# Attention over sorted edges: the products that bring run ends to their nodes get their operands exchanged, with a ScalarE copy and one small product behind them

## What was changed

`best_of` took the one-hot matrix as the loaded operand and the run ends (4 x heads columns) as the streamed one, four products for a step. Now `hand_over` loads the run ends and streams the one-hot matrix, 128 columns, with the four products adding into one tile of 16 x heads rows; `ends` is laid out so that each of the four falls into its own rows, with zeros elsewhere. ScalarE copies this tile to SBUF (`hand_out`, behind the weighing of rows), and a new `best_of` of one product with the identity turns it back to nodes by rows. `hand_over` runs four steps ahead, so `ends`, the one-hot matrix and the terms are made one step earlier than before; six one-hot buffers stand in place of four and three buffers for sums in place of four. The unread products fall from four to two for a step. In VectorE's interleaved chains `top_of` now goes ahead of `gap_of`.

```diff
+    EH, HOT, SUMS = GROUP * 4 * H, 6, 3
-        onehot = sb("onehot", [P, 4, GROUP * P])
+        onehot = sb("onehot", [P, HOT, GROUP * P])
-        ends = sb("ends", [P, 2, GROUP, 4, H])
+        ends = sb("ends", [P, 2, 5 * EH])
+        by_end = sb("by_end", [EH, 2, P])
...
+            def hand_out(j):
+                act.wait_ge(handed, j + 1)
+                if j >= 2:
+                    act.wait_ge(maxed, j - 1)
+                act.copy(by_end[:, j % 2, :], handed_ps[j % 2][0:EH, 0:P]).then_inc(handed_out, 1)
...
-            for j in range(-4, STEPS):
+            for j in range(-5, STEPS):
                 if exists(j):
                     weigh(j)
+                if exists(j + 3):
+                    hand_out(j + 3)
                 if exists(j + 1):
                     factor_of(j + 1)
-                if exists(j + 4):
-                    terms_of(j + 4)
+                if exists(j + 5):
+                    terms_of(j + 5)
...
-            def best_of(j):
-                pe.wait_ge(onehots, j + 1)
-                pe.wait_ge(ends_made, j + 1)
-                if j >= 2:
-                    pe.wait_ge(bests, j - 1)
-                for k in range(GROUP):
-                    ins = pe.matmul(best_ps[j % 2][:, cols(k, 4 * H)], onehot[:, j % 4, cols(k, P)],
-                                    ends[:, j % 2, k, :, :].rearrange("p q h -> p (q h)"), start=True, stop=True)
-                ins.then_inc(maxed, 1)
...
-            for j in range(-3, STEPS):
+            def hand_over(j):
+
+                pe.wait_ge(onehots, j + 1)
+                pe.wait_ge(ends_made, j + 1)
+                if j >= 2:
+                    pe.wait_ge(handed_out, j - 1)
+                for k in range(GROUP):
+                    ins = pe.matmul(handed_ps[j % 2][0:EH, 0:P], ends[:, j % 2, cols(k, EH)],
+                                    onehot[:, j % HOT, cols(k, P)], start=(k == 0), stop=(k == GROUP - 1))
+                ins.then_inc(handed, 1)
+
+            def best_of(j):
+                pe.wait_ge(handed_out, j + 1)
+                if j >= 2:
+                    pe.wait_ge(bests, j - 1)
+                pe.matmul(best_ps[(j + 1) % 2][:, 0:EH], by_end[:, j % 2, :], mem.ident[0:EH, 0:EH], start=True, stop=True
+                          ).then_inc(maxed, 1)
+
+            for j in range(-4, STEPS):
                 if exists(j):
                     sum_of(j)
                 if exists(j + 2):
                     look_up(j + 2)
-                stream(STREAMED // 2)
                 if exists(j + 3):
                     best_of(j + 3)
-                stream(STREAMED // 2)
+                stream(1)
+                if exists(j + 4):
+                    hand_over(j + 4)
+                stream(1)
...
-                chains = [(gap_of, j + 1, 4), (top_of, j + 2, 6), (end_of, j + 3, 4)]
+                chains = [(top_of, j + 2, 6), (gap_of, j + 1, 4), (end_of, j + 4, 4)]
...
-                if exists(j + 3):
-                    onehot_of(j + 3)
+                if exists(j + 4):
+                    onehot_of(j + 4)
```

More of the change, by code:

```diff
@@ L1684, in _ @@
             over_pairs(dve, step)
-STREAMED = 4
 class Attention:
@@ L1928, in attend @@
         weighed = sb("weighed", [P, 2, GROUP, H, C + 1])
-        small_ps = [ph.psum(f"small_ps{u}", [P, 512]) for u in range(2)]
+        small_ps, handed_ps = ([ph.psum(f"{x}{u}", [P, 512]) for u in range(2)] for x in ("small_ps", "handed_ps"))
         best_ps, look_ps = ([small_ps[u][:, cols(x, 256)] for u in range(2)] for x in range(2))
+        sums_ps = [ph.psum(f"sums_ps{u}", [P, 512]) for u in range(SUMS)]
         spare_ps = ph.psum("spare_ps", [P, 512])
-        sums_ps = [ph.psum(f"sums_ps{u}", [P, 512]) for u in range(4)]
         landed = [sem(f"landed{r}") for r in range(DEEP)]
         key_loaded = [sem(f"key_loaded{r}") for r in range(DEEP)]
-        (cleared, arrived, freed, term_ins, dists, hots, rels, onehots, turns, scans, backs, ends_made, maxed,
+        (cleared, arrived, freed, term_ins, dists, hots, rels, onehots, turns, scans, backs, ends_made, handed, handed_out, maxed,
          bests, cands, overs, growns, drops, raised, looked, scores, lows, gaps, cuts, factors, weights,
@@ L1938, in attend @@
             sem(x) for x in ("cleared", "arrived", "freed", "term_ins", "dists", "hots", "rels", "onehots", "turns",
-                             "scans", "backs", "ends_made", "maxed", "bests", "cands", "overs", "growns", "drops",
+                             "scans", "backs", "ends_made", "handed", "handed_out", "maxed", "bests", "cands", "overs", "growns", "drops",
                              "raised", "looked", "scores", "lows", "gaps", "cuts", "factors", "weights",
@@ L2051, in sum_of @@
                 pe.wait_ge(act_weighed, j + 1)
-                if j >= 4:
-                    pe.wait_ge(added, j - 3)
+                if j >= SUMS:
+                    pe.wait_ge(added, j - SUMS + 1)
                 for k in range(GROUP):
-                    ins = pe.matmul(sums_ps[j % 4][:, 0:W], onehot[:, j % 4, cols(k, P)],
+                    ins = pe.matmul(sums_ps[j % SUMS][:, 0:W], onehot[:, j % HOT, cols(k, P)],
                                     weighed[:, j % 2, k, :, :].rearrange("p h c -> p (h c)"),
@@ L2127, in top_of @@
                     dve.wait_ge(maxed, j + 1)
-                    dve.tensor_reduce(best[:, u, :], best_ps[u][:, 0:GROUP * 4 * H].rearrange("p (x h) -> p h x", h=H),
+                    dve.tensor_reduce(best[:, u, :], best_ps[1 - u][:, 0:EH].rearrange("p (x h) -> p h x", h=H),
                                       AX.X, ALU.max).then_inc(bests, 1)
@@ L2169, in end_of @@
                     if j >= 2:
-                        dve.wait_ge(maxed, j - 1)
-                    dve.tensor_tensor(ends[:, u, :, :, :],
+                        dve.wait_ge(handed, j - 1)
+                    dve.tensor_tensor(ends[:, u, :].rearrange("p (k c) -> p k c", k=GROUP)[:, :, 0:4 * H]
+                                      .rearrange("p k (q h) -> p k q h", h=H),
                                       back[:, u, 0:GROUP * H].rearrange("p (k h) -> p k h", h=H).unsqueeze(2)
@@ L2184, in onehot_of @@
                 dve.wait_ge(rels, j + 1)
[L2185 to L2188, removed]
+                if j >= HOT:
+                    dve.wait_ge(products, j - HOT + 1)
+                dve.tensor_tensor(onehot[:, j % HOT, :].rearrange("p (k n) -> p k n", n=P),
                                   mem.iota[:, :].unsqueeze(1).broadcast_to([P, GROUP, P]),
@@ L2208, in add @@
                     dve.wait_ge(products, j + 1)
-                    dve.scalar_tensor_tensor(into, into, factor[:, j % 4, :], sums_ps[j % 4][:, 0:W], ALU.mult, ALU.add
+                    dve.scalar_tensor_tensor(into, into, factor[:, j % 4, :], sums_ps[j % SUMS][:, 0:W], ALU.mult, ALU.add
                                              ).then_inc(added, 1)
@@ L2216, in add @@
                     dve.wait_ge(products, j + 1)
-                    dve.tensor_tensor(into, into, sums_ps[j % 4][:, 0:W], ALU.add).then_inc(added, 1)
+                    dve.tensor_tensor(into, into, sums_ps[j % SUMS][:, 0:W], ALU.add).then_inc(added, 1)
             dve.memset(terms[:, :, :], 0.0).then_inc(cleared, 1)
-            for j in range(-4, STEPS + 1):
+            dve.memset(ends[:, :, :], 0.0).then_inc(cleared, 1)
+            dve.wait_ge(cleared, 2)
+            for j in range(-5, STEPS + 1):
                 if exists(j):
                     weigh(j)
-                if exists(j + 4):
-                    rel_of(j + 4)
-                chains = [(gap_of, j + 1, 4), (top_of, j + 2, 6), (end_of, j + 3, 4)]
+                if exists(j + 5):
+                    rel_of(j + 5)
+                chains = [(top_of, j + 2, 6), (gap_of, j + 1, 4), (end_of, j + 4, 4)]
                 for part in range(6):
```

## The computation

```python
def gat_layer(x, src, dst, W, a_src, a_dst, bias, heads, out_ch):
    n = x.shape[0]
    xW = (x @ W).reshape(n, heads, out_ch)
    alpha_s = jnp.sum(xW * a_src, axis=-1)
    alpha_d = jnp.sum(xW * a_dst, axis=-1)
    e = jax.nn.leaky_relu(alpha_s[src] + alpha_d[dst], SLOPE)
    m = jax.ops.segment_max(e, dst, num_segments=n)
    w = jnp.exp(e - m[dst])
    z = jax.ops.segment_sum(w, dst, num_segments=n)
    alpha = w / z[dst]
    out = jax.ops.segment_sum(xW[src] * alpha[:, :, None], dst, num_segments=n)
    return out.reshape(n, heads * out_ch) + bias
...
h = jax.nn.elu(gat_layer(x, src, dst, W1, a_src1, a_dst1, b1, H, C))
return gat_layer(h, src, dst, W2, a_src2, a_dst2, b2, 1, F_DIM)
```

## Baseline

| | |
|---|---|
| time, median of 3 runs | 10558.67 us (10547.98 to 10565.35) |
| the profiled execution | 10540.21 us |
| its span | 10538.5 us |
| busy over the span: TensorE / its weight loads | 7300.8 us (69%) / 5184.6 us (49%) |
| VectorE, ScalarE, GpSimd | 5132.1 us (49%), 2933.3 us (28%), 6326.3 us (60%) |
| first gather of the first and of the second attention layer | 7674.8 us, 9211.1 us |
| last gather of the first and of the second attention layer | 8972.5 us, 10393.7 us |

### Its profile

The page is one execution under the profiler, slowest core; times in us unless marked ns, Lnnn a source line. Parts: engine busy times, 40 slices in busy tenths (PEclk is TensorE's granted clock), DMA queues, the critical chain, the costliest instruction groups (busy, mean ns, idle before and its releaser), DMA issues. The chain is left out here.

```text
span 10538.5 us, 147001 instructions
## 1 busy us (share of the span) xinstructions
PE 7300.8 (69%) x30834; PEld 5184.6 (49%) x30834; DVE 5132.1 (49%) x19230; ACT 2933.3 (28%) x8312; POOL 6326.3 (60%) x6501
## 2 busy tenths in 40 slices
PE   0770356688566688677745667867888888699996
PEld 0330244443344443466634454334567777477774
DVE  8337122310245410244442345875367777667776
ACT  0220000012000012000023333444467777355553
POOL 4777777767777767777757774011066555076652
PEclk8885688898777888788977788987989999789998
DMA  1220233344455444444433332000144433154443
GB/s 46 100 99 1 63 103 101 101 136 144 148 162 168 143 133 145 133 124 123 127 97 103 100 102 80 14 9 7 43 140 130 119 110 102 43 153 137 128 119 101
DMA packets 640715, 1090.26 MB, mean 103 GB/s; under 512 B 241840, under 2 KB 321744, under 8 KB 638992
## 3 DMA queue, kind: packets, MB, share of 16 engines
q0 software_dynamic: 275968, 646.67, 22.0%
q1 hardware_dynamic: 364048, 435.89, 12.9%
HBM read 863.36 MB, written 218.68 MB: 103 GB/s over the span
## 5 line engine op out<-in xcount | busy, mean ns | idle before, releaser
L865 POOL DMA_INDIRECT rel_sum_rows<-rel_table,packed x2352 | 2352.2, 1000 | 753.8 <-issue 715.6
L908 PE MATMUL rel_sum_sums_ps<-rel_sum_rows,rel_sum_onehot 128*128 x5856 | 1790.8, 465 | 1419.1 <-ACTq L829 1229.4
L908 PEld LDWEIGHTS rel_sum_sums_ps<-rel_sum_rows,rel_sum_onehot 128*128 128x128 f32 x5856 | 1311.8, 233 | 1810.9 <-issue 1592.0
L607 PE MATMUL rel_product_ps<-rel_w,rel_turned 128*128 128x512 f32 (+1 forms) x3000 | 1272.9, 582 | 306.1 <-DVE rel_out L629 156.7
L1979 POOL DMA_INDIRECT x_nodes<-rows,packed x784 | 775.9, 990 | 645.3 <-POOLq L74 237.7
L1979 POOL DMA_INDIRECT x_nodes<-head_rows,packed x784 | 771.5, 984 | 638.1 <-SPq L1971 324.7
L955 DVE TENSOR_TENSOR acc<-acc,rel_sum_sums_ps 128x256 f32 (+1 forms) x732 | 308.1, 421 | 1686.0 <-PE rel_sum_sums_ps L908 1684.9
L607 PEld LDWEIGHTS rel_product_ps<-rel_w,rel_turned 128*128 128x128 f32 x3000 | 589.5, 201 | 951.6 <-issue 631.4
L2055 PE MATMUL attend_sums_ps<-attend_weighed,attend_onehot 128*128 128x260 f32 (+1 forms) x3904 | 1031.1, 411 | 30.2 <-issue 16.9
L668 POOL DMA_INDIRECT slots<-packed,dst_bucket x784 | 783.8, 1000 | 362.7 <-issue 249.3
L865 POOL DMA_INDIRECT mean_sum_rows<-table,packed x784 | 781.3, 996 | 329.5 <-issue 234.0
(11 more groups left out here) (335 smaller groups left out, 11360.4 us busy)
## 6 DMA issues: line engine op xcount, KB each, us to landing
rel_table<-rel_out SPq DMA_DIRECT2D x600, 256.0 KB
x_nodes<-key_rows SPq DMA_DIRECT2D x392, 256.0 KB
rel_sum_key_row<-key_rows SPq DMA_DIRECT2D x196, 256.0 KB
rel_sum_rows<-rel_table,packed POOLq DMA_INDIRECT x2352
rel_sum_erow<-edge_rows SPq DMA_DIRECT2D x196, 132.0 KB
rel_edge_rows<-in_attr SPq DMA_DIRECT2D x98, 256.0 KB
slots<-packed,dst_bucket POOLq DMA_INDIRECT x784, 2.1
edge_rows<-rel_edge_rows,src_bucket POOLq DMA_INDIRECT x784
```

What stands on the lines that cost most here:

```text
L607: ins = pe.matmul(self.product_ps[c][:, 0:n], self.turned[u][:, cols(k, P)], self.w[:, k, c * 512:c * 512 + n], start=(k == 0), stop=(k == 1))
L865: pool.indirect_dma_start(rows[:, n % (DEEP * GROUP), 0:D], None, table, bass.IndirectOffsetOnAxis(at.packed[:, n, 0:1], 0)).then_inc(land ...
L908: ins = pe.matmul(sums_ps[j % 4][:, 0:width], onehot[:, j % HOTS, cols(k, P)], rows[:, bass.ds(first + k, 1), :].rearrange("p a c -> p (a ...
```

## On the chip

Change in run time: -0.29%.

The changed kernel takes 10522.59 us (median of 7 runs, 10513.58 to 10544.0) against 10561.96 us (10545.02 to 10565.35) of the kernel before in the same series: a ratio of 0.9971, 95% interval 0.996 to 0.9983. It is faster by about 39 us, a fifth of what was forecast, and 10522.59 us lies above the forecast range.

What follows compares the result with a forecast made beforehand. With the running-maximum loop opened, TensorE's queue binds (first layer: ScalarE at about 4.2 us beside stalls). Steps shrink 0.33 us (second layer) and 0.48 us (first), over 244 each 80 + 117, about 197 us: 10370 us, between 10280 and 10490 us.

Steps and rivals of the forecast that it cites:

- The step that failed: First layer: ScalarE, at 3.9 us a step, takes the copy too, reaching about 4.2 us beside its stalls; 4.95 us expected.
- The loop: Both attention layers: look-up to look-up through the running maximum, 4.97 us, binds; the change shrinks it to about 3.8 us.
- TensorE's own work: TensorE's queue: exchanged products about as the old, small one adds 0.25 us, unread ones save 0.43 us: 4.3 us.
- The unread products: TensorE, both attention layers: two fewer unread products a step save 0.43 us.
- slower case: New hop over ScalarE delays the small product, clock falls, each step gains 0.2 us: about 10660 us; chance of slower 0.08.

## Review

### Why the prediction was right in direction and five times too large

**The main cause.** The kernel gained 39 us instead of 197 us because the new ScalarE copy, which waits until TensorE has ended its round, was put ahead of the factors, terms, hot matrix and exponentials of that round. With the copy moved behind the exponentials and nothing else changed, the kernel took 10323.99 us, 199 us less than the changed kernel's 10522.59 us (182 us less if each is set against the kernel before of its own series, 10544.84 and 10561.96 us). The steps at ScalarE's reads of step numbers account for 186 us of it: they ran 224 us over the common step in the two layers of the changed kernel and 38 us with the copy last. ScalarE's order is fixed: in 1100 us of the second layer it stood 322 us at the copy, and its reads (105.4 us in 30 places) then came after that wait, where before the change they came ahead of a wait of 313.5 us that took them up, so VectorE's wait for the exponentials rose from 20.4 to 220.7 us and TensorE's sums waited 26 times instead of once. The Trainium skill ("TensorE: Matmul & The Clock Gate", section "Architectural detail: the array is 16× 32×32, not 1× 128×128") calls ScalarE's queue strictly first in, first out; the trace agrees: in the 1.39 us in which the copy waits, nothing behind it starts.

**The step that failed.** The prediction priced the copy as about 0.3 us more of ScalarE's busy time ("takes the copy too and reaches about 4.2 us beside its stalls") and expected 4.6 us a step in the second layer and 4.95 us in the first. Busy time was about right (900.70 us for 221 steps of the first layer, 4.08 us a step). What it left out, and so put at nothing, is the wait: the copy holds up all of ScalarE's later work in a fixed order until TensorE has ended its round. The means became 5.09 us in the second layer and 5.24 us in the first; with the copy behind the exponentials they were 4.61 and 4.91 us, nearly what was forecast, and 10324 us lies inside the forecast range. For the first layer that is partly luck: the forecast took ScalarE for the limit, while TensorE sets the common step of 4.57 us there, without a pause, and long steps add the other 0.33 us.

**The loop.** The prediction said that the loop through the running maximum binds and that the change opens it. That was right for the first layer: TensorE stood about 0.6 us ahead of most look-ups there (128.0 us in 174 places of 1190 us), and the common step fell from 5.12 to 4.57 us. For the second it rested on one step of 4.97 us, from 9900.95 to 9905.92, which was a long one. The look-ups of the kernel before just ahead of it stand 4.59 us apart:

```profile
9891.77 1.05 PE L2066 MATMUL attend_small_ps<-att_pair,attend_hot_t 128*128 x8
...
9896.36 1.05 PE L2066 MATMUL attend_small_ps<-att_pair,attend_hot_t 128*128 x8
```

The common step was 4.60 us there, with a pause of TensorE of about 0.12 us, and it became shorter by only 0.13 us.

**TensorE's own work.** Forecast 4.3 us a step at full clock, measured 4.46 to 4.47 us in the second layer. From starts in the trace the exchanged products take 0.98 us, not the 0.81 us from the first old product to the next kind, and the small one 0.32 us, not 0.25 us; of these 0.24 us some came back elsewhere in the round.

**The unread products.** The prediction counted two of them less as 0.43 us saved and feared a lower clock only in its slower case. The clock held (0.98 and 0.96), but not by itself: the kernel before with two unread products less fell to 0.76 and 0.72 and took 10793.03 us, 240 us more than with four. So something in the rest of the change keeps the clock, such as the 128 columns that the exchanged products stream or TensorE's shorter standing; they weren't tested apart.

**The slower case.** The prediction's way to a slower kernel, 10660 us, named the place, the copy behind the weighing, but another way (the small product held up and the clock falling). The clock didn't fall, and the wait hurt ScalarE's later work: TensorE shows no wait of the small product for the copy in either layer's window.

Left open: what the exchanged order of VectorE's chains and the changed numbers of buffers do by themselves, which wasn't tried, and where the long steps of the kernel before came from, of whose 177 us in the two layers only 30 us stand at ScalarE's reads.

### What to carry to other kernels

An instruction that waits for another engine is not priced by its own length alone: everything behind it in its engine's fixed order moves to after that wait. Put it behind the work that the next stage needs, and look for rare long pauses of that engine, such as reads of step numbers, that its working ahead has hidden so far. Before a step length goes into a sum, take the distribution over many steps, as one step can be a long one. And products that nobody reads may hold up the clock, so leave them out only with the granted clock beside the time.

### What the runs showed of the hardware

Reads of eight steps' numbers into ScalarE's registers held it for about 3.4 to 3.5 us each (91.8 us in 27 and 105.4 us in 30 places), reads of one step's numbers for 1.2 us in the changed kernel (180.6 us in 151) and 0.7 us in the kernel before (144.3 us in 203). That is more than an eighth, so finer reads cost more in all. And TensorE's granted clock went from 0.95 to 0.72 though the engine's busy share even rose, from 1050.60 to 1066.90 us of 1100 us, when two unread products a step were left out: a busy share near the whole stretch doesn't tell that the clock is full, as products at the lower level fill the time too.
